# The bridge from attention to feed-forward in column halves, and weight splits moved to ScalarE and GpSimd

### Which function is being tuned?

```python
def layer(x, Wq, Wk, Wv, Wo, w_gate, w_up, w_down):   # x: (2, 1024, 512) float32
    x = x + attention(layernorm(x), Wq, Wk, Wv, Wo)   # 32 query heads of 16, 8 key heads, rope, causal
    h = layernorm(x)
    gate = silu(h @ w_gate.T)                         # w_gate, w_up: (1376, 512)
    return x + (gate * (h @ w_up.T)) @ w_down.T       # w_down: (512, 1376)
```

### What does the change do?

For the last head the first four key tiles now go, for all 256 query rows, into one bank (bank 7), and the other four, which touch rows 128 to 255 only, into bank 3. VectorE joins the second half twice, once from each bank. The residual is a pair of fp32r matmuls for each half (high and low part of the rows, split by GpSimd at head 3) issued after unit 3 of the last head, where it was an fp32 matmul for each half in the bridge. The layer norm is written in two column halves, the transposes go by column half, ScalarE makes the high part of rows 0 to 127 and VectorE that of rows 128 to 255. The first feed-forward tile does its products with the high part of the input first, and those with the low part last. The casts of the first three gate and up tiles go from VectorE to ScalarE (heads 4 and 5), the subtractions from VectorE to GpSimd (heads 5 to 7). The casts of the first three down tiles, on ScalarE before and after, move to head 6 from heads 6 and 7, and their subtractions on GpSimd to head 7.

```diff
-        o_last = [ps[:, s, 0:P] for s in (7, 3)]
-        xt2_ps = [[ps[:, s, 0:HID // 2] for s in pair] for pair in ((2, 7), (4, 5))]
+        o_last = ps[:, 3, 0:P]
+        xt2_ps = [[ps[:, s, 0:HID // 2] for s in pair] for pair in ((2, 7), (3, 5))]
...
-        DOWN_AT = {NKV - 2: (0,), NKV - 1: (1, 2)}
-        DOWN_UPPER = {(NKV - 2, 9): 0, (NKV - 1, 6): 1, (NKV - 1, 7): 2}
+        OWN_AT = {3: (0, 1)}
+        UP_UPPER = {(NKV - 4, 9): 0, (NKV - 3, 4): 1, (NKV - 3, 8): 2}
+        UP_LOWER = {NKV - 3: 0, NKV - 2: 1, NKV - 1: 2}
+        DOWN_AT = {NKV - 1: (0, 1, 2)}
+        DOWN_UPPER = {(NKV - 2, 2): 0, (NKV - 2, 5): 1, (NKV - 2, 8): 2}
 
         LATE_PARTS = {1: (LATE[1], 0), 3: (LATE[1], 1)}
         LAST_PAIR = NKV // 2 - 1
         VALUES_TIMES = {LAST_UNIT[3]: [(0, 0), (0, 1)], LAST_UNIT[5]: [(0, 2), (0, 3)], 1: [(1, 4), (1, 5), (1, 6)]}
+        LAST_VALUES = {LAST_UNIT[2]: (0, 1), LAST_UNIT[5]: (2, 3)}
         PROJECT_AFTER = {(NKV - 2, 4): (0, 0), (NKV - 2, 5): (0, 1), (NKV - 2, 7): (1, 0), (NKV - 2, 8): (1, 1),
-                         (NKV - 1, 5): (2, 0), (NKV - 1, 7): (2, 1)}
+                         (NKV - 1, 6): (2, 0), (NKV - 1, 8): (2, 1)}
...
+            def up_lower(i):
+                pool.wait_ge(up_hi_done, i + 1)
+                pool.tensor_tensor(up_lo[:, i, :, :, :].rearrange("p w k c -> p (w k c)"),
+                                   up_raw[:, i, :, :, :].rearrange("p w k c -> p (w k c)"),
+                                   up_hi[:, i, :, :, :].rearrange("p w k c -> p (w k c)").bitcast(F32),
+                                   ALU.subtract).then_inc(up_lo_soon, 1)
+
+            def split_own(a):
+                pool.wait_ge(own_in, 16)
+                pool.tensor_copy(own_hi[:, a, :], own[:, a, :]).then_inc(own_hi_done, 1)
+                pool.wait_ge(own_hi_done, a + 1)
+                pool.tensor_tensor(own_lo[:, a, :], own[:, a, :], own_hi[:, a, :].bitcast(F32), ALU.subtract
+                                   ).then_inc(own_lo_done, 1)
...
+                for a in OWN_AT.get(n, ()):
+                    split_own(a)
+                if n in UP_LOWER:
+                    up_lower(UP_LOWER[n])
...
+            def up_upper(i):
+                act.wait_ge(up_loaded[i], 16)
+                act.activation(up_hi[:, i, :, :, :].rearrange("p w k c -> p (w k c)"),
+                               up_raw[:, i, :, :, :].rearrange("p w k c -> p (w k c)"), ACT.Copy).then_inc(up_hi_done, 1)
...
-            act.activation(xn2[:, 0, :], y_ps[0], ACT.Identity, bias=shift[:, ST:ST + 1], scale=rstd[:, ST:ST + 1]
-                           ).then_inc(xn2_done[0], 1)
-            for a in range(OT):
-                for half in range(2):
-                    act.wait_ge(x2_turned, 2 * a + half + 1)
-                    act.activation(xn2_hi[:, 2 * half:2 * half + 2, a * P:(a + 1) * P],
-                                   xt2_ps[a][half].rearrange("p (k t) -> p k t", t=P), ACT.Copy).then_inc(xn2_hi_done, 1)
+            for half in range(2):
+                to = slice(half * HID // 2, (half + 1) * HID // 2)
+                act.activation(xn2[:, 0, to], y_ps[0][:, to], ACT.Identity, bias=shift[:, ST:ST + 1], scale=rstd[:, ST:ST + 1]
+                               ).then_inc(xn2_done[0], 1)
+            for half in range(2):
+                act.wait_ge(x2_turned, OT * half + 1)
+                act.activation(xn2_hi[:, 2 * half:2 * half + 2, 0:P], xt2_ps[0][half].rearrange("p (k t) -> p k t", t=P),
+                               ACT.Copy).then_inc(xn2_hi_done[0], 1)
...
-                if i < USPLIT:
-                    dve.wait_ge(up_loaded[i], 16)
-                    dve.tensor_copy(up_hi[:, s, :, :, :].rearrange("p w k c -> p (w k c)"),
-                                    up_raw[:, i, :, :, :].rearrange("p w k c -> p (w k c)")).then_inc(up_hi_done, 1)
...
-            def last_head(a):
+            def join_last(from_o, a):
+
+                to = slice(a * P, (a + 1) * P)
+                dve.scalar_tensor_tensor(o_sums[:, 0, to], from_o, half_rows[:, 0:1], o_sums[:, 0, to], ALU.mult, ALU.add
+                                         ).then_inc(sums_joined, 1)
+                dve.scalar_tensor_tensor(o_vals[:, 0, to], from_o, half_rows[:, 1:2], o_vals[:, 0, to], ALU.mult, ALU.add
+                                         ).then_inc(vals_joined, 1)
+
+            def last_sums(a):
 
                 pair, to = LAST_PAIR, slice(a * P, (a + 1) * P)
-                dve.wait_ge(pv_done, NS * (NKV - 1) + (OT_STEPS if a == 0 else NS))
-                if a == 0:
-                    dve.wait_ge(o_copied, 4 * pair + 2)
-                    dve.wait_ge(attn_done, pair)
-                dve.scalar_tensor_tensor(o_sums[:, 0, to], o_last[a], half_rows[:, 0:1], o_sums[:, 0, to], ALU.mult, ALU.add
-                                         ).then_inc(sums_joined, 1)
-                dve.scalar_tensor_tensor(o_vals[:, 0, to], o_last[a], half_rows[:, 1:2], o_vals[:, 0, to], ALU.mult, ALU.add
-                                         ).then_inc(vals_joined, 1)
-                dve.wait_ge(sums_joined, pair + a + 1)
+                dve.wait_ge(sums_joined, pair + (1 if a == 0 else 3))
...
-            for i in range(USPLIT):
-                split_up(i)
-            last_head(0)
+            dve.wait_ge(pv_done, NS * (NKV - 1) + OT_STEPS)
+            dve.wait_ge(o_copied, 4 * LAST_PAIR + 2)
+            dve.wait_ge(attn_done, LAST_PAIR)
+            join_last(o_ps[:, 0:P], 0)
+            last_sums(0)
             last_values(0)
-            last_head(1)
+            join_last(o_ps[:, P:OWN], 1)
+            dve.wait_ge(pv_done, NS * NKV)
+            dve.wait_ge(sums_joined, LAST_PAIR + 2)
+            dve.wait_ge(vals_joined, LAST_PAIR + 2)
+            join_last(o_last, 1)
+            last_sums(1)
             last_values(1)
...
-            for a in range(OT):
-                for half in range(2):
+                    for half in range(2):
+                        to = slice(half * HID // 2, (half + 1) * HID // 2)
+                        dve.tensor_scalar(xn2[:, a, to], y_ps[a][:, to], mean_var[:, ST + a, 0:1], rstd[:, ST + a:ST + a + 1],
+                                          ALU.subtract, ALU.mult).then_inc(xn2_done[a], 1)
+            for half in range(2):
+                dve.wait_ge(x2_turned, OT * half + 2)
+                dve.tensor_copy(xn2_hi[:, 2 * half:2 * half + 2, P:OWN], xt2_ps[1][half].rearrange("p (k t) -> p k t", t=P)
+                                ).then_inc(xn2_hi_done[1], 1)
+            for half in range(2):
+                for a in range(OT):
                     to = slice(a * P, (a + 1) * P)
-                    dve.wait_ge(xn2_hi_done, 2 * a + half + 1)
+                    dve.wait_ge(xn2_hi_done[a], half + 1)
                     dve.tensor_tensor(xn2_lo[:, 2 * half:2 * half + 2, to], xt2_ps[a][half].rearrange("p (k t) -> p k t", t=P),
                                       xn2_hi[:, 2 * half:2 * half + 2, to].bitcast(F32), ALU.subtract).then_inc(xn2_lo_done, 1)
...
-                        if n < NKV - 1:
+                        if n < NKV - 1 or t < OT_STEPS:
                             mm = pe.matmul(o_ps[rows, GR * t:].rearrange("p (g r) -> p g r", r=GR), v, head,
-                                           start=(t == 0), stop=(t == ST - 1), skip_group_check=True)
-                            continue
-                        for a in range(OT):
-                            g0, g1 = max(t, a * ST // OT), (a + 1) * ST // OT
-                            if g0 < g1:
-                                mm = pe.matmul(o_last[a][rows, GR * (g0 - a * ST // OT):].rearrange("p (g r) -> p g r", r=GR), v,
-                                               head[:, g0 - t:g1 - t, :], start=(t == 0), stop=(t == g1 - 1),
-                                               skip_group_check=True)
+                                           start=(t == 0), stop=(t == (OT_STEPS if n == NKV - 1 else ST) - 1),
+                                           skip_group_check=True)
+                        else:
+                            mm = pe.matmul(o_last[rows, GR * (t - OT_STEPS):].rearrange("p (g r) -> p g r", r=GR), v, head,
+                                           start=(t == OT_STEPS), stop=(t == ST - 1), skip_group_check=True)
...
-                pe.wait_ge(own_in, 16)
-                return pe.matmul(y_ps[a], ident[:, :], own[:, a, :], start=False, stop=False, skip_group_check=True)
+                pe.wait_ge(ident_set, 5)
+                pe.wait_ge(own_lo_done, a + 1)
+                for part in (own_hi, own_lo):
+                    pe.matmul(y_ps[a], ident_r[:, :], part[:, a, :], start=False, stop=False, skip_group_check=True)
...
+                            times_values(n, j)
                     if (n, e) in PROJECT_AFTER:
                         project(*PROJECT_AFTER[n, e])
-            for j in range(4, NS):
```

(34 more changed lines are left out.)

### What did one profiled run look like?

The page is one execution under the profiler, slowest core; times in us unless marked ns, Lnnn a source line. Parts: engine busy times, 40 slices in busy tenths (PEclk is TensorE's granted clock), DMA queues, the critical chain, the costliest instruction groups (busy, mean ns, idle before and its releaser), DMA issues.

```text
span 176.7 us, 3921 instructions; the slowest of 8 cores (173.1 to 176.7 us)
## 1 busy us (share of the span) xinstructions
PE 161.5 (91%) x1442; PEld 117.7 (67%) x1442; DVE 114.9 (65%) x271; ACT 93.0 (53%) x202; POOL 63.4 (36%) x111
## 2 busy tenths in 40 slices
PE   6759999979869899999999999899799999999992
PEld 6659999848423536444454645456799999999991
DVE  1496659677687677996899649658545555555221
ACT  3255663722563678685968666971744444442111
POOL 8993004006841021440423055250006666665400
PEclk9978999999996999999999999999999999999998
DMA  6999302275856420097739505563004510000003
GB/s 131 214 325 337 95 0 91 79 157 148 158 156 163 110 104 4 3 238 257 266 95 295 158 0 149 171 216 128 0 0 122 148 45 0 4 0 0 0 0 119
DMA packets 11711, 20.70 MB, mean 117 GB/s; under 512 B 2557, under 2 KB 5117, under 8 KB 11565
## 3 DMA queue, kind: packets, MB, share of 16 engines
q1 hardware_dynamic: 11639, 20.45, 40.8%
q10 hardware_dynamic: 54, 0.01, 0.0%
HBM read 18.32 MB, written 2.10 MB: 116 GB/s over the span
## 4 chain that ended last, share of the span: by engine, by line
PE 73%; DMA 8%; DVE 5%; issue 5%; SPq 4%; ACT 2%; DVEq 0%; ACTq 0%
PE banks L1309 18%; PE banks L1321 9%; PE banks L1203 8%; PE banks L1180 8%; PE banks L1153 7%; PE banks L1220 4%; PE banks L1066 4%; DMA x_in<-in_x_keys 3%; PE banks L1078 3%; DMA q_rows<-q_rows_dram 3%; DMA q_stack<-neg_max_t 2%; PE banks L1110 2%; PE banks L1058 2%; PE banks L1051 2%; SPq L382 2%
## 5 line engine op out<-in xcount | busy, mean ns | idle before, releaser
L893 DVE CUSTOM_DVE_ANT_0 masked<-banks,mask 128x1024 bf16<-128x1024 f32 (+3 forms) x64 | 45.8, 750 | 13.8 <-PE banks L1153 13.4
L678 ACT ACTIVATE probs<-banks 128x512 f32<-128x512 f32 (+3 forms) x88 | 40.6, 527 | 19.5 <-PE banks L1183 15.7
L1180 PE MATMUL banks<-q_stack,k_stack 115*128 115x512 bf16 (+1 forms) x96 | 29.4, 335 | 1.8 <-DMA q_stack<-neg_max_t 0.8
L1153 PE MATMUL banks<-k_stack,q_stack 112*128 112x512 bf16 (+1 forms) x96 | 25.9, 339 | 4.5 <-DVE maxima L893 4.2
L1309 PE MATMUL banks<-xn_hi,up_hi 128*128 128x256 f32 (+1 forms) x88 | 24.9, 283 | 0.4 <-DVE xn_lo L1024 0.4
L1309 PE MATMUL banks<-xn_hi,up_lo 128*128 128x256 f32 (+1 forms) x88 | 24.9, 283 | 0.0
L1309 PE MATMUL banks<-xn_lo,up_hi 128*128 128x256 f32 (+1 forms) x88 | 24.9, 282 | 0.0
L554 POOL CAST wd_hi<-wd_raw 128x512 fp32r<-128x512 f32 (+1 forms) x8 | 9.7, 1208 | 27.5 <-PE banks L1321 27.5
L1180 PEld LDWEIGHTS banks<-q_stack,k_stack 115*128 115x128 bf16 x96 | 9.4, 98 | 13.8 <-ACT probs L678 7.1
L1203 PE MATMUL banks<-probs,v_all 128*32 128x256 f32 (+7 forms) x448 | 18.1, 291 | 0.0
L1153 PEld LDWEIGHTS banks<-k_stack,q_stack 112*128 112x128 bf16 x96 | 8.2, 100 | 14.2 <-DVE maxima L893 6.6
(11 more groups left out here) (129 smaller groups left out, 296.3 us busy)
## 6 DMA issues: line engine op xcount, KB each, us to landing
up_raw<-in_wgu_t SPq DMA_DIRECT2D x10, 512.0 KB, 5.1
wd_raw<-in_wd_t SPq DMA_DIRECT2D x10, 256.0 KB, 3.2
x_in<-in_x_keys SPq DMA_DIRECT2D x8, 256.0 KB, 7.1
q_rows<-q_rows_dram SPq DMA_DIRECT2D x8, 192.0 KB, 3.8
k_stack<-k_rows_dram SPq DMA_DIRECT2D x6, 192.0 KB, 4.3
w_in<-in_wqkv_t SPq DMA_DIRECT2D x1, 1024.0 KB, 12.1
wo_in<-in_wo_t SPq DMA_DIRECT2D x4, 256.0 KB, 3.0
k_rows_dram<-k_parts SPq DMA_DIRECT2D x2, 384.0 KB, 3.4
```

The source lines that it names most:

```text
L678: act.activation(probs[:, (NS * n + j) % PRING, at:at + cols], ring_ps[i % ERING][:, 0:cols], ACT.Exp, scale=SCALE).then_inc(ring_read, 1)
L893: dve.tensor_tensor_reduce(masked[:, i % MRING, 0:w], max_ps[:, b0:b0 + w], mask[:, SEQ - w:], 1.0, NEG, ALU.add, ALU.max, maxima[:, n % 2 ...
L1153: mm = pe.matmul(max_ps[:, b0 + k0:b0 + k1], q_stack[s][0:STACK, g * GCOLS:(g + 1) * GCOLS], k_stack[0:STACK, n, k0:k1], start=True, stop= ...
L1180: mm = pe.matmul(ring_ps[i % ERING][:, at:at + cols], k_stack[0:STACKM, n, t * P:(t + 1) * P], q_stack[s][0:STACKM, q0:q0 + cols], start=T ...
```

### How fast was the old version?

| what | value |
|---|---|
| median of 3 runs | 178.65 us (178.57 to 178.9) |
| the profiled execution | 178.52 us, span of its slowest core 176.7 us |
| TensorE matmul busy | 161.5 us, 91% |
| VectorE busy | 114.9 us, 65% |
| ScalarE busy | 93.0 us, 53% |
| GpSimd busy | 63.4 us, 36% |
| VectorE idle before its first join of the last head, after the weight splits | 3.54 us |
| last values matmul of the last head starts | 117.80 us |
| first feed-forward matmul starts | 126.42 us |

### What was expected?

TensorE was taken to bound attention and feed-forward, a serial VectorE chain the bridge between. A 0.9 us gain (0.45 us later projection counted in) less 0.3 us for casts gave net 0.6 us: 178.0 us, range 177.1 to 179.1.

### Did it help?

The edit cost 0.85% of the run time.

The changed kernel took 180.99 us in the median of 20 runs (179.85 to 182.19), beside 179.64 us for the kernel before in the same job. The ratio is 1.0085, 95% interval 1.0057 to 1.0114: slower by about 1.5 us by the ratio and 1.35 us by the medians, where 0.6 us faster was forecast. Run again in a later job, it came out at 1.0041 (1.0004 to 1.0078).

The account below looks back on a forecast made before the run.

Parts of the forecast that it names:

- ScalarE's casts hold TensorE up a little: Under the last four heads: three 1.035 us casts among the exponentials hold TensorE up, earlier down casts free the last head; 0.3 us charged.
- the second join costs 0.6 us, less 0.15 us from the residual: In the bridge: two more 0.34 us VectorE operations, partly overlapped, against the moved residual matmul; second half's projection ends about 0.45 us later.
- the column halves start the first feed-forward matmul at 125.5: Behind the projection: high parts on two engines, low parts hidden behind 16 matmuls; start was 126.42, gain 0.9 us, 0.45 counted in.
- the first matmul's start goes into the time one for one: After the bridge: the feed-forward part keeps TensorE full, so its first matmul's gain or loss enters the time almost one for one.
- VectorE's lost splits bring nothing: Under the heads: VectorE splits taken away ended before its 3.5 us idle wait at the last head, so no gain.
- The strongest contrary way: Under the heads: ScalarE's casts stall the score ring, 1.5 us lost against 0.9 gained, giving 179.2 us; slower had chance 0.22.

### Why was the prediction wrong?

It said 178.0 us, 0.6 us faster, within 177.1 to 179.1; the time was 180.99 us, 0.85% slower than before. About 1.0 us of that distance is no fault of a step: the forecast started from the median of 3 runs, 178.65 us, and the same kernel took 179.64 us in 20 runs beside the changed one. Another 1.09 us lies between the 0.6 us faster that was said and the 0.49 us longer that like stretches of the traces show: the bridge is 0.67 of it, an instruction of the prologue that the forecast did not count 0.23, and ScalarE's casts 0.19. What is left lies outside of those stretches, and most of it is open (below).

**The main cause.** Three added costs lie on the path and outweigh what the change wins: ScalarE's casts of weight tiles amid the exponentials of head 5 (0.57 us), GpSimd's cast of the identity matrix to fp32r ahead of a memset that VectorE waits for (0.23 us), and the second join of the second half in the bridge (0.74 us). Against them stand 0.97 us from the bridge in column halves and 0.08 us in the last head: 0.57 + 0.23 + 0.74 - 0.97 - 0.08 = 0.49 us longer on like cores. With all three costs taken out the kernel took 178.47 us, 0.9938 of before (0.9902 to 0.9973), the first exponential, the interval of head 5 (from ScalarE's copy of head 4's sums to that of head 5's) and the bridge each moving by their own term (0.23, 0.57, 0.74 us). With the weight splits alone the head 5 interval grew by the same 0.57 us; with the change to the tail alone the bridge and the last head gained 0.31 us.

**Step: ScalarE's casts hold TensorE up a little, 0.3 us net.** Mis-sized: 0.49 us, with the 0.08 us of the last head. The three casts of 1.035 us cost 0.57 us in head 5 and nothing in head 4, and nothing came back in the last head for the down casts moved out of it (its length stayed 7.20 us with the weight splits alone). In heads 4 and 5 ScalarE idles 1.11 us behind unit 7 (a unit is one tile of scores) and 0.63 us behind unit 9. One cast stood behind unit 9 and was free, one stood in a run of five exponentials and delayed a score matmul by 0.44 us, and one behind unit 8 cost the other 0.13 us. With all three behind unit 7, of heads 4, 5 and 6, the cost is 0.00. The average busy share, 53%, hides this.

**Step: the second join costs 0.6 us, less 0.15 us from the residual.** The mechanism was right, the sizes were off. The joins are two operations, but the second pair waits for the first to be written: the pair starts 0.74 us after the first pair, not 0.6. Counted from the first join, the second half's projection started 0.65 us later, its layer norm statistics 0.75 us. The residual's 0.15 us did not come: with the residual moved and one join only, the statistics started 5.42 us after the first join, where it was 5.41.

**Step: the column halves start the first feed-forward matmul at 125.5, a net gain of 0.9 us.** This is the step that failed by most. The order by high parts works as said: 16 matmuls cover the low parts and the low parts leave the chain. From the second half's statistics to the first matmul it takes 3.16 us where it took 4.15 (before, core 0: 122.27 to 126.42), so the halves give 1.0 us. The forecast needed 1.35. Net of the join the gain is 0.23 us, not 0.9. That the first matmul's start goes into the time one for one held: 0.24 us there, 0.23 us at the last gate.

**Step left out: the prologue.** The sum had no term for the identity's cast to fp32r in GpSimd's first 10 us, though the change adds it. VectorE's first normalise takes 1.70 us beside GpSimd's memset, where the next takes 0.55 us, and ends 0.3 us after the memset. The 0.29 us cast moves the memset by 0.23 us, and the first exponential with it: 46.36 to 46.38 us with that cast alone, where it was 46.13.

**Step: VectorE's lost splits bring nothing.** Held. Its idle ahead of the first join rose from 3.54 to 10.44 us. The Trainium skill, "Perfetto Trace Analysis", section "Optimizing Scalar/DVE Operations", says that offloading to ScalarE may pay when VectorE is saturated. This case lies outside of that condition: VectorE had idle time where its splits stood, and ScalarE's run of exponentials in head 5 had no gap.

**The strongest contrary way** had named the casts on ScalarE, with 1.5 us lost and 179.2 us. The mechanism was there at 0.57 us, but it took the prologue and the join to turn the sum. Its 1.5 us does not follow from its own terms either: three casts of 1.035 us less one cast's room are about 2.1 us, or 2.5 us with a down cast's 0.62.

**What the sum leaves open.** The like stretches give 0.49 us, and the time outside the slowest core's span adds 0.19 us (below): 0.68 us, 0.4%. The second measurement, 1.0041, is that. The first, 1.0085 in 20 runs, is 0.7 us (by the medians) to 0.85 us (by the ratio) more, and its whole interval lies above. Its mean span was 176.08 us, where the second measurement had 175.71; no trace shows a stretch that holds this rest, and its cause stays open. That the changed kernel meets more stretches at the lower clock was a theory; the identity's cast alone, with the same shift in the prologue, had the mean clock of before (0.9945) and no longer time. It isn't settled for the changed kernel as a whole: its mean clock was 0.9919 in its first 20 runs, 0.9923 in the next 11, against 0.9934 before beside the latter.

### What carries over to other kernels?

An engine that is 53% busy on average may have no gap where you put new work: place it behind the instruction where the timeline shows that engine waiting (1.11 us here; a cast of 1.035 us cost nothing there). Account for each instruction that the diff adds, one-off ones in the prologue too, by who waits for that engine. When work is split to start earlier, look at the serial engine that has to do one piece more: 0.74 us of joins ate most of 0.97 us of earlier start.

### What did the runs show that was not expected?

The slowest of 8 cores is a noisy measure: the like stretches agree within 0.02 us while the changed kernel's spans in one execution reach from 173.8 to 178.0 us. A part of that is the clock. Stretches 8 to 18 and 46 to 60 us of the changed kernel, core 1 and then core 4. The columns are the stretch and its length, the busy time of TensorE's matmuls, its weight loads, VectorE, ScalarE and GpSimd (instructions in brackets), the granted clock as a share of full, the busy share of the DMA engines, and GB/s:

```profile
8.00:18.00 10.00, 7.70 (x47) 7.16 (x46) 8.18 (x22) 4.59 (x11) 6.74 (x20) 0.83 0.99 296
46.00:60.00 14.00, 10.56 (x83) 4.67 (x82) 10.55 (x26) 7.24 (x16) 5.36 (x12) 0.88 0.70 151
```

```profile
8.00:18.00 10.00, 7.68 (x57) 6.94 (x56) 8.23 (x26) 6.20 (x15) 6.82 (x20) 1.00 1.02 318
46.00:60.00 14.00, 10.83 (x116) 5.19 (x114) 11.00 (x33) 8.88 (x21) 4.21 (x11) 1.00 0.54 133
```

Core 1 was granted 1.2 instead of 2.4 GHz for a part of both stretches (0.83 and 0.88 of full in the mean), and its first exponential came at 48.02 us against 46.37. Every kernel here has cores with such a stretch, the one before included (47.80 against 46.13). So the mean span over all cores and executions was the sharper measure, beside the stretches:

| kernel | mean span against before | by the rows |
|---|---|---|
| identity's cast alone | +0.10 (error 0.18) | +0.23 |
| weight splits alone | +0.65 (0.25) | +0.57 |
| tail alone | -0.29 (0.17) | -0.31 |
| changed, identity's cast late | +0.35 (0.23) | +0.26 |
| changed, again | +0.53 (0.20) | +0.49 |
| three costs out | -1.19 (0.16) | -0.97 |

The first row fits both its 0.23 us and nothing, so the identity's cast rests on the traces and on the kernel with all three costs out.

The time is also more than the slowest core's span by an amount that depends on the kernel: 1.82 us before, 1.80 with the identity's cast alone, 1.79 with the tail alone, 2.11 with the weight splits alone, and 1.99 to 2.02 in the others that have them. The kernels with weight splits on ScalarE and GpSimd pay 0.2 to 0.3 us there. What it is made of was not found: it lies outside of what the trace records.
